# Attention chunks with 49-row Gram matmuls and scaled features instead of block-diagonal pairs and scaled maps

### Which function is being tuned?

```python
def _attn(feat):
    a = feat / (jnp.linalg.norm(feat, axis=1, keepdims=True) + EPS_ATTN)
    a = jax.nn.relu(jnp.einsum('bcn,bdn->bcd', a, a))
    a = a / (jnp.sum(a, axis=1, keepdims=True) + EPS_ATTN)
    return a
...
xf = xm.reshape(b, c, h * w)
a1 = _attn(xf)
x_5 = jnp.einsum('bcd,bdn->bcn', a1, xf).reshape(b, c, h, w)
a2 = _attn(x_0.reshape(b, c, h * w))
x_6 = jnp.einsum('bcd,bdn->bcn', a2, xf).reshape(b, c, h, w)
return _cbr(x_0 + x_5 + x_6, w6)
```

### Which lines change?

The copy "apart" with its zeros is gone, and with it half of the loads and GpSimd's part. Each Gram matrix has a matmul of its own with 49 rows and 128 columns; those of the low partitions and those of the high ones alternate and go to two PSUM banks. VectorE writes two scaled copies of the chunk's features, one for each map (xs, 784 columns), instead of scaling and adding maps. TensorE applies both maps of each image and adds them in PSUM, so it applies 16 maps a chunk where it applied 8. The two new waits on the relu are for pairs of banks.

```diff
@@ -187,9 +185,9 @@
         PAIRS = CB // 2
         att = [[travel[:, (2 * u + k) * ATT_W:(2 * u + k + 1) * ATT_W].rearrange("p (m c) -> p m c", c=C)
                 for k in range(2)] for u in range(2)]
-        apart_cols = [gu_y12[:, E * EXPERT_W[1] + i * 2 * ATT_W:E * EXPERT_W[1] + (i + 1) * 2 * ATT_W] for i in range(3)]
-        apart_cols.append(travel[:, 4 * ATT_W:6 * ATT_W])
-        apart = [[apart_cols[2 * u + k].rearrange("p (m h c) -> p m h c", h=2, c=C) for k in range(2)] for u in range(2)]
+        XS_AT = 4 * ATT_W
+        XS_W = 2 * CB * NPIX
+        xs = [travel[:, XS_AT + u * XS_W:XS_AT + (u + 1) * XS_W].rearrange("p (k n b) -> p k n b", k=2, b=CB) for u in range(2)]
         A2g = sb("A2g", [P, GW])
 
         spare = [gram_dn[:, :, :, :].rearrange("p u m c -> p (u m c)")[:, i * GW:(i + 1) * GW] for i in range(3)]
...
@@ -312,11 +310,7 @@
 
         def image_of(bank, i):
 
-            return bank + CB // 2 * i
-
-        def firsts(h):
-
-            return [8 * h + m for m in (0, 1, 4, 5)]
+            return 2 * (bank // 2) + i + PAIRS * (bank % 2)
 
         SPLIT = ((0, HALF), (HALF, ROW))
 
...
@@ -469,7 +463,6 @@
                 for h in range(2):
                     rows, images = slice(64 * h, 64 * h + NPIX), (a1_d, a2_d)[k][:, ds(CB * c + h * PAIRS, PAIRS), :]
                     sp.dma_start(att[u][k][rows, :, :], images).then_inc(a_ld[u], 16)
-                    sp.dma_start(apart[u][k][rows, :, h, :], images).then_inc(a_ld[u], 16)
 
             def load_att(c, u):
 
...
@@ -480,7 +473,7 @@
             for g in range(GROUPS):
                 if g == GROUPS - 2:
 
-                    sp.wait_ge(a_zero, 2)
+                    sp.wait_ge(c_add, GROUPS)
                     stored(c_a2o)
                     for c in range(2):
                         load_kind(c, c, 1)
...
@@ -642,20 +635,6 @@
             weigh(1, 1, 1)
             over_groups_ahead(po, conv_step)
 
-            po.wait_ge(c_add, GROUPS)
-            po.memset(travel[:, 0:6 * ATT_W], 0.0).then_inc(a_zero, 1)
-            po.wait_ge(d_cv, GROUPS)
-            po.memset(gu_y12[:, E * EXPERT_W[1]:E * EXPERT_W[1] + 6 * ATT_W], 0.0).then_inc(a_zero, 1)
-
-            def scale_first(c, u):
-                po.wait_ge(a_inv, 2 * c + 2)
-                po.sem_inc(tick, 1)
-                for m in firsts(1)[VEC_FIRSTS[1]:]:
-                    a1 = gram[u][:, m, :]
-                    ins = po.tensor_scalar(a1, a1, ginv[u][:, m:m + 1], None, ALU.mult)
-                ins.then_inc(a_first, 1)
-
-            over_chunks(po, scale_first)
             send(1)
             send_back(1)
             po.wait_ge(R[1]["expd"], 2)
...
@@ -886,8 +865,10 @@
 
                     wait_from(act, a_app, c - 1)
                     for m in range(4):
+                        k, i = divmod(m, 2)
+                        at = CB * k + image_of(b, i)
                         ins = act.activation(gram[u][:, 4 * b + m, :], ps[b][:, m * P:(m + 1) * P], ACT.Relu,
-                                             accum_out=gsum[u][:, 4 * b + m:4 * b + m + 1])
+                                             accum_out=gsum[u][:, at:at + 1])
                     ins.then_inc(a_relu, 1)
 
             over_chunks(act, relu_step)
...
@@ -1148,28 +1129,34 @@
 
 
             def grams(c, u, k_th):
-                pe.wait_ge(a_ld[u], 128 * k_th)
-                for b in range(PAIRS):
-
-                    wait_from(pe, a_relu, 4 * (c - 1) + b + 1)
+                pe.wait_ge(a_ld[u], 64 * k_th)
+                for pair in range(2):
+
+                    wait_from(pe, a_relu, 4 * (c - 1) + 2 * pair + 2)
                     for k in range(2):
-                        ins = mm(ps[b][:, 2 * k * P:2 * (k + 1) * P], att[u][k][0:64 + NPIX, b, :],
-                                 apart[u][k][0:64 + NPIX, b, :, :], start=True, stop=True)
-                    ins.then_inc(a_gram, 1)
-
-            xf = catB[:, :].rearrange("p (n b) -> p b n", b=B)
+                        for q in range(2):
+                            at = (2 * k + q) * P
+                            last = k == 1 and q == 1
+
+                            low = att[u][k][0:NPIX, 2 * pair + q, :]
+                            ins = mm(ps[2 * pair][:, at:at + P], low, low, start=True, stop=True)
+                            if last:
+                                ins.then_inc(a_gram, 1)
+                            high = att[u][k][64:64 + NPIX, 2 * pair + q, :]
+                            ins = mm(ps[2 * pair + 1][:, at:at + P], high, high, start=True, stop=True)
+                            if last:
+                                ins.then_inc(a_gram, 1)
 
             def apply(c, u):
 
                 wait_from(pe, a_z, c - 1)
+                pe.wait_ge(a_xs, c + 1)
                 for b in range(4):
-                    if b % 2 == 0:
-                        pe.wait_ge(a_xs, 2 * c + b // 2 + 1)
                     for i in range(2):
                         at = image_of(b, i)
-                        image = xf[:, ds(CB * c + at, 1), :].squeeze(1)
-                        ins = mm(ps[4 + u][:, at * NPIX:(at + 1) * NPIX], gram[u][:, 4 * b + i, :], image,
-                                 start=True, stop=True)
+                        for k in range(2):
+                            ins = mm(ps[4 + u][:, at * NPIX:(at + 1) * NPIX], gram[u][:, 4 * b + 2 * k + i, :],
+                                     xs[u][:, k, :, at], start=k == 0, stop=k == 1)
                 ins.then_inc(a_app, 1)
 
             grams(0, 0, 1)
...
@@ -1525,46 +1512,30 @@
             over_norm(GROUPS - 1, 0)
 
 
-            def column_scale(c, u):
-                q = Chain(ve, a_vec, KA * c)
-
-                wait_from(ve, a_first, c - 1)
-                for h in range(2):
-
-                    ve.wait_ge(a_relu, 4 * c + 2 * h + 2)
-                    part = slice(8 * h, 8 * h + 8)
-                    q.order(v.tensor_scalar(ginv[u][:, part], gsum[u][:, part], EPS_ATT, None, ALU.add))
-                    v.reciprocal(ginv[u][:, part], ginv[u][:, part]).then_inc(a_inv, 1)
-                    ve.wait_ge(a_inv, 2 * c + h + 1)
-                    for m in firsts(h)[:VEC_FIRSTS[h]]:
-                        a1 = gram[u][:, m, :]
-                        q.mark(v.tensor_scalar(a1, a1, ginv[u][:, m:m + 1], None, ALU.mult))
-                assert q.n == KA, q.n
-
-            def add_matrices(c, u):
-                ve.wait_ge(a_vec, KA * (c + 1))
-                for h in range(2):
-                    if h == 1:
-
-                        ve.wait_ge(a_first, c + 1)
-                    for m in firsts(h):
-                        a1, a2 = gram[u][:, m, :], gram[u][:, m + 2, :]
-                        ins = v.scalar_tensor_tensor(a1, a2, ginv[u][:, m + 2:m + 3], a1, ALU.mult, ALU.add)
-                    ins.then_inc(a_xs, 1)
+            xf = catB[:, :].rearrange("p (n b) -> p n b", b=B)
+
+            def scale_features(c, u):
+                q = Chain(ve, a_vec, 2 * c)
+                ve.wait_ge(a_relu, 4 * c + 4)
+                q.order(v.tensor_scalar(ginv[u][:, :], gsum[u][:, :], EPS_ATT, None, ALU.add))
+                q.order(v.reciprocal(ginv[u][:, :], ginv[u][:, :]))
+
+                wait_from(ve, a_app, c - 1)
+                v.tensor_tensor(xs[u], xf[:, :, ds(CB * c, CB)].unsqueeze(1).to_broadcast((P, 2, NPIX, CB)),
+                                ginv[u][:, :].rearrange("p (k b) -> p k b", k=2).unsqueeze(2).to_broadcast((P, 2, NPIX, CB)),
+                                ALU.mult).then_inc(a_xs, 1)
 
             def add_products(c, u):
                 ve.wait_ge(a_app, c + 1)
-                z = uT[:, :].rearrange("p (n b) -> p b n", b=B)[:, ds(CB * c, CB), :]
-                v.tensor_tensor(z, z, ps[4 + u][:, 0:CB * NPIX].rearrange("p (b n) -> p b n", n=NPIX),
+                z = uT[:, :].rearrange("p (n b) -> p n b", b=B)[:, :, ds(CB * c, CB)]
+                v.tensor_tensor(z, z, ps[4 + u][:, 0:CB * NPIX].rearrange("p (b n) -> p n b", n=NPIX),
                                 ALU.add).then_inc(a_z, 1)
 
-            column_scale(0, 0)
-            add_matrices(0, 0)
+            scale_features(0, 0)
 
             def att_step(c, u):
-                column_scale(c, u)
+                scale_features(c, u)
                 add_products(c - 1, 1 - u)
-                add_matrices(c, u)
 
             att_step(1, 1)
             with ve.Fori(1, CHUNKS // 2) as i:
```

More of the change, by code:

```diff
@@ L66 @@
 CHUNKS = B // CB
-VEC_FIRSTS = (4, 2)
-KA = 2 + sum(VEC_FIRSTS)
 PAIRS_X = (ROW + 1) // 2
@@ L150, in build @@
         rb_s = [sb(f"rb{r}", [P, E]) for r in range(2)]
-        gu_y12 = sb("gu_y12", [P, max(E * EXPERT_W[0], 2 * SIDE * PW, E * EXPERT_W[1] + 3 * CB * C)])
+        gu_y12 = sb("gu_y12", [P, max(E * EXPERT_W[0], 2 * SIDE * PW)])
         gu_s = [gu_y12[:, 0:E * EXPERT_W[r]] for r in range(2)]
@@ L294, in build @@
         a_ld = [sem(f"a_ld{u}") for u in range(2)]
```

(2 more changed lines are left out.)

### What does the profiler show before the change?

The page is one execution under the profiler, slowest core; times in us unless marked ns, Lnnn a source line. Parts: engine busy times, 40 slices in busy tenths (PEclk is TensorE's granted clock), DMA queues, the critical chain, the costliest instruction groups (busy, mean ns, idle before and its releaser), DMA issues.

```text
span 856.2 us, 18495 instructions
## 1 busy us (share of the span) xinstructions
PE 626.0 (73%) x3918; PEld 525.3 (61%) x3919; DVE 494.9 (58%) x1811; ACT 440.2 (51%) x1574; POOL 424.3 (50%) x565
## 2 busy tenths in 40 slices
PE   2888830079999996187999837988958725999940
PEld 2566720079999996133445426777758625999940
DVE  4588761047777785899124527676757751333336
ACT  2566621068989995055423325566615423666630
POOL 3057777747888887764200102111105773666644
PEclk9856555589999998589999969798866757999985
DMA  6711112123333332432101164333221112222235
GB/s 231 213 40 55 54 54 80 54 70 91 89 96 89 90 89 71 168 130 87 43 1 52 56 214 127 103 115 111 74 98 39 52 64 75 79 70 70 63 114 212
DMA packets 76819, 78.82 MB, mean 92 GB/s; under 512 B 12179, under 2 KB 63380, under 8 KB 76388
## 3 DMA queue, kind: packets, MB, share of 16 engines
q1 hardware_dynamic: 66852, 57.72, 22.3%
q0 software_dynamic: 9920, 20.57, 7.2%
HBM read 46.11 MB, written 32.15 MB: 91 GB/s over the span
## 4 chain that ended last, share of the span: by engine, by line
PE 31%; DVE 9%; DMA 9%; issue 4%; SPq 3%; ACT 3%; POOL 1%; DVEq 0%; ACTq 0%; POOLq 0%
PE ps L1021 6%; PE ps L1037 6%; PE ps L1156 6%; DMA gu_y<-attention_x 4%; PE ps L1108 2%; DMA travel<-expert_results 2%; PE ps L949 1%; PE ps L1110 1%; DVE stat L1198 1%; ACT travel L684 1%; SPq L471 1%; PE ps L1142 1%; DVE X L1463 1%; PE ps L963 1%; PE ps L921 1%
## 5 line engine op out<-in xcount | busy, mean ns | idle before, releaser
L597 POOL DMA_INDIRECT expert_results<-O,dest x161 | 166.9, 1037 | 70.3 <-issue 38.8
L1021 PE MATMUL ps<-xT,uT 128*128 128x128 f32 x1288 | 174.2, 279 | 0.5
L1021 PEld LDWEIGHTS ps<-xT,uT 128*128 128x128 f32 x1288 | 159.1, 194 | 3.3 <-issue 2.7
L572 POOL DMA_INDIRECT expert_slots<-travel,pos x105 | 101.5, 967 | 90.3 <-DVE pos L1330 58.9
L1013 PE MATMUL ps<-ident,XB 128*128 128x128 f32 x161 | 44.9, 279 | 69.4 <-DMA XB<-expert_slots 69.4
L889 ACT ACTIVATE gram_dn<-ps 128x128 f32<-128x128 f32 x256 | 66.7, 311 | 54.7 <-PE ps L1156 54.5
L1405 DVE SCALAR_TENSOR_TENSOR hid<-ps,uT,gate 128x128 f32<-128x128 f32 x210 | 63.9, 346 | 49.6 <-ACT gate L768 48.5
L1156 PE MATMUL ps<-gu_y,travel 113*128 113x256 f32 x192 | 65.7, 490 | 28.6 <-DMA gu_y<-attention_xf 15.6
L774 ACT ACTIVATE hid<-ps,uT 128x128 f32<-128x128 f32 x224 | 64.1, 369 | 33.2 <-PE ps L1021 33.2
L751 ACT ACTIVATE xT<-ps 128x128 f32<-128x128 f32 x161 | 45.7, 284 | 67.2 <-PE ps L1013 55.3
L655 POOL TENSOR_SCALAR gram_dn<-gram_dn,ginv 128x128 f32<-128x128 f32 x32 | 20.8, 660 | 119.0 <-DVE ginv L1537 119.0
(11 more groups left out here) (241 smaller groups left out, 1238.6 us busy)
## 6 DMA issues: line engine op xcount, KB each, us to landing
XB<-expert_slots SPq DMA_DIRECT2D x161, 66.0 KB
travel<-expert_results SPq DMA_DIRECT2D x21, 448.0 KB, 4.2
travel<-attention_x SPq DMA_DIRECT2D x48, 98.0 KB
travel<-attention_xf SPq DMA_DIRECT2D x32, 98.0 KB
gu_y<-attention_xf SPq DMA_DIRECT2D x32, 98.0 KB
out<-X SPq DMA_DIRECT2D x7, 448.0 KB, 2.8
gu_y<-in_wtab SPq DMA_DIRECT2D x1, 3088.0 KB, 16.4
X<-in_x SPq DMA_DIRECT2D x1, 2688.0 KB, 8.9
```

What stands on the lines that cost most here:

```text
L572: po.indirect_dma_start(out=slots[r], out_offset=bass.IndirectOffsetOnAxis(ap=pos[t][:, k, n:n + 1], axis=0), in_=TG[r][t][k][:, n, :], in ...
L597: po.indirect_dma_start(out=results[r], out_offset=bass.IndirectOffsetOnAxis(ap=dest[u][:, 0:1], axis=0), in_=O[u % OUT_SLOTS][:, :], in_o ...
L1021: ins = mm(ps[2 + u % 4][:, c * BLK:(c + 1) * BLK], WB[u % W_SLOTS][:, c * P:(c + 1) * P], xT[u % 2][:, :], start=True, stop=True)
```

### What were the times without the change?

| what | value |
|---|---|
| median of 3 runs | 859.84 us (855.82 to 863.89) |
| span of the profiled execution | 856.2 us |
| busy PE / PEld / DVE | 626.0 / 525.3 / 494.9 us |
| busy ACT / POOL | 440.2 / 424.3 us |
| Gram matmuls (L1156), first and last start | 506.3 and 618.5 us |
| their weights, 113x128 | 190 to 191 ns in the median |
| time ACT waited for L1156 | 54.5 us |
| time POOL waited for the reciprocals | 119.0 us |

### What happened to the run time?

Change in run time: +5.7%.

The changed kernel takes 909.56 us (median of 4 runs, 906.73 to 912.84), the kernel before 857.83 us in the same comparison (4 runs, 852.46 to 863.89). The ratio is 1.0574, with a 95% interval of 1.0539 to 1.0609: slower by 5.7%, where faster was forecast.

A forecast was written before the change was run, and what follows sets the result against it. The prediction took TensorE to become the bound in the attention stage: 6 us a chunk instead of 7.2 us saves 16 us, 2 us are given back, and with a margin for waits the kernel takes 847 us, range 836 to 865.

The forecast's parts named there:

- a busy TensorE should also keep the full clock: Attention stage: TensorE, kept busy by the change, would run at the full clock, where its mean was 0.87 before.
- the sum: Whole kernel: 6 us a chunk, 16 us less, 2 us given back and a margin for waits, giving 847 us.
- The rival it named: Attention stage: the halves' weight loads do not overlap, TensorE busy at 7.6 us a chunk, about 868 us; no separate chance.
- the halves run at once: Gram matmuls: low and high row halves mostly overlap, taking 1.9 us a chunk instead of 3.5 us one behind the other.
- the bound moved: Attention stage: loads leave the path, VectorE's work is off the limit, GpSimd drops out; TensorE bounds, its apply 3.8 us.
- The small terms: Ends of the attention stage: the start saves about 1 us; the exposed last apply costs about 3 us more.
- the forecast's saving: Attention stage: 6 us a chunk against 7.2 us, 16 us less, with 2 us given back.

### Why was the prediction wrong?

The prediction was 847 us, 836 to 865, with 0.58 for faster and 0.10 for slower by over 1%; 909.6 us was measured.

- **Main cause.** With the Gram matmuls on 49 rows beside the 49-column apply, TensorE's granted clock stayed at 0.50, 1.2 GHz, for nearly the whole attention stage, with TensorE busy 20.00 of every 20 us. A chunk of 8 images took 10.71 us instead of 7.2 us, 3.7 us in Gram matmuls and 7.0 us in the apply; over 14 chunks that is 49 us of the 52 us lost. Two variants that differ only in the rows that the Gram matmuls read show it (both leave out a part: the first does not separate two images, the second forms the maps of half the images twice): with 113 rows the clock was 1.00 but for two falls of some 3 us (0.96 from 560 to 600 us, 0.91 from 600 to 620 us) and the kernel took 865.45 us, with 49 rows on one half it was 0.50 and the kernel took 965.19 us.
- **The step that failed** is "a busy TensorE should also keep the full clock", which stood in the sum without a row to bear it. In its place: 0.50 for 144 us on end with TensorE busy in all of them. In the kernel before the clock fell around the waits for loads, 1.3 to 3.0 us long, and rose again in the burst of 113-row matmuls that followed. But a busy TensorE at the low clock was in that trace: the bursts at 535.14 and 606.76 us ran 16 records without a gap in 6.8 us, 0.43 us each, where the full clock gives 0.215 us. That this could last for a whole stage was in no rival of the prediction. The rival it named, weight loads of the two halves that don't overlap, with about 868 us, did not happen.
- **Busy was not enough.** With TensorE busy throughout, the granted clock was 0.50 in one kernel and 1.00 in another, so busy time in the profile's sense is not by itself what earns the clock. The Trainium skill, page "TensorE: Matmul & The Clock Gate", section "What's actually happening", says that the clock is set by how busy the array has been, full after a sustained busy stretch and half after an idle one. By that rule, read with the profile's busy time, this stage should have run at the full clock; the measurement differs and decides.
- **Right: the halves run at once.** A low and a high Gram matmul start 10 ns apart or less, their weight loads too; the burst took 3.7 us at half clock and 1.98 us where the clock was full (with the apply's columns streamed twice or three times), against 1.9 us forecast. The Trainium skill, on the same page, section "The mechanism", says that matmuls on different groups of rows overlap with their weight loads, and the trace agrees.
- **Right: the bound moved.** After the first one the loads left the chain, VectorE and GpSimd stayed off it, and the apply doubled. At the full clock its 32 records took 3.53 us in the run with the old Gram matmuls, against 3.8 us forecast.
- **The small terms had the right sign.** From the issue of the first loads to the first Gram matmul 3.0 us passed instead of 5.3 us, 2 us saved where about 1 us was forecast; the last apply took 7.0 us at half clock instead of 3.6 us, where about 3 us more was forecast.
- **What the change would have brought.** 1.98 + 3.53 = 5.51 us a chunk, both measured at the full clock, in different kernels; 14 chunks of 5.2 us less than now put the kernel at about 837 us, an estimate that holds if nothing else becomes the limit. So the forecast's saving was there to be had at the full clock, and the clock turned it over.
- **Two things together lose the clock.** The 49-column apply is part of it: streaming its columns twice, with 49-row Gram matmuls, brought the clock back to 1.00 and the kernel to 871.83 us, 38 us faster than the change with less work. Streamed three times it was at 1.00 as well, but the longer apply, 8.71 us a chunk, ate the gain (913.74 us). And the 49-column apply kept the full clock nearly all the time beside the old 113-row Gram matmuls (864.09 us). So neither alone settles it; either more rows in the Gram matmuls or more columns in the apply is enough here. Where the limit between the two levels lies was not measured; with 113 rows too the clock fell once or twice for some 3 us in the stage with no wait before it (0.91 from 600 to 620 us in both kernels), so it was not held without a break. Whether 49-row Gram matmuls would have kept the clock beside the old, half as long apply was not tried.

### What carries over to other kernels?

Before matmuls are packed onto part of the array's rows, read the granted clock of the stretch and ask what will still earn it: a saving of half the streaming time is lost at once if the whole stage then runs at 1.2 GHz, the matmuls beside it included, as the apply here (3.5 us a chunk at the full clock, 7.0 us at half). A stage with TensorE busy to 100% and clock 0.50 was the mark of this, and the test is cheap: give the matmuls more rows or more columns and see whether the time falls. Before columns are widened, look at how they lie in memory: here, 32 bytes apart, they cost more than their number says.

### What was not expected of the hardware?

- The granted clock was 0.50 for 144 us on end (534 to 678 us) with TensorE busy all the time, and the rows that the Gram matmuls read moved it: 113 rows 1.00 for most of the stage, 49 rows 0.50, with equal columns and records.
- More streamed columns made a kernel faster: 98 for 49, 871.83 us for 909.56 us.
- Columns that lie 8 elements (32 bytes) apart streamed slowly at the full clock: 98 in 0.185 us (5.92 us for 32 records) and 147 in 0.272 us (8.71 us for 32), 1.9 ns each, where 128 contiguous columns took 0.11 us, 0.9 ns each. At 49 columns it does not show: 0.110 us a record, and 49 of them at 1.9 ns are 0.093 us. That the spacing is the cause was not isolated. The Trainium skill, page "SBUF — State Buffer", section "Door 1: The DMA port swizzle (why `[64,N]` ≈ `[32,N]`)", says that reads which leave a 16-byte line with every element pay for it, which fits these rows.
- With the halves one after the other in blocks of eight records, the burst took 5.06 us at half clock, where the same 32 records all on one half took 7.1 us: matmuls of different halves ran at once although they did not alternate.
